# A first stage with other engines for its weights and gate rows, and its first convolution over three banks

### What does this kernel compute?

```python
mod = (silu(c) @ wmod).reshape(8, 6, 1, 128)
sa, ca, ga, sb, cb, gb = (mod[:, i] for i in range(6))
ga = (2 * (ga >= 0) - 1) * maximum(abs(ga), 0.25)      # and gb likewise
h = layernorm(x) * (1 + ca) + sa
q = apply_rope((h @ W_in.T)[..., :128])                # only q of q, k, v is used
zxbcdt = rmsnorm(q, norm_pre_w) @ W_zxbcdt.T           # z 256, xBC 512, dt 4 columns
xBC = silu(causal_conv4(xBC, conv_w) + conv_b)
dt = softplus(dt + dt_bias)
y = ssd(xBC, dt, -exp(A_log)) + D_param * x_ssm
x = x + ga * (rmsnorm(y * silu(z), norm_gated_w) @ W_out.T + q)
h = layernorm(x) * (1 + cb) + sb
x = x + gb * top2_of_8_experts(h)
```

### What does the change do?

Four things change in the first stage. ScalarE instead of VectorE copies the transposed weights (wzT, wdt, hb, woT) and the raw gate rows out of PSUM, ahead of its slots, and takes the exponential of A_log there too. GpSimd instead of VectorE clamps the gate rows, in five steps. The normalisation of a chunk, (x - mean) * rstd, is a `scalar_tensor_tensor` with the rstd broadcast along the row as its second tensor, in place of a `tensor_scalar` with two scalars per partition. The four blocks of the first batch's convolution go to banks 7, 0, 7 and 1 in slots 6 to 11 instead of all to bank 7 in slots 7 to 11. With these the gate columns, the small weight scalings and the statistics of batches 4 and 5 move from slots 0 and 1 to slot 0, and six dummy matmuls ahead of the modulation product become seven behind the weight transposes.

```diff
         wdt = sb("wdt", [P, NH])
+        npwh = sb("npwh", [P, 1])
         woT = sb("woT", [P, NX, P])
...
         a_d, a_xa, a_nm = sem("a_dt"), sem("a_normalised_too"), sem("a_offsets")
-        a_wo = sem("a_gated_weights")
+        a_wo, s_row = sem("a_gated_weights"), sem("gate_row_step")
         a_qg, a_Tq, a_xq = sem("a_q_gated"), sem("a_q_turned"), sem("a_x_plus_q")
...
                 nc.scalar.activation(rstd[:, part], lnv[:, part], ACT.Exp, scale=-0.5).then_inc(s_rs, 1)
+            act.wait_ge(s_mr2, 1)
+            raw = bank[6][0:NB, 0:4 * P].rearrange("p (a d) -> p a d", d=P)
+            nc.scalar.activation(modrow[:, 0:2, :], raw[:, 1:3, :], ACT.Copy)
+            nc.scalar.activation(modrow[:, 2:4, :], raw[:, 0:4:3, :], ACT.Copy).then_inc(s_pra, 1)
             rstds(1, slice(0, NT // 2))
+            npw = cols[:, R_NP:R_NP + 1]
+            act.wait_ge(s_pre, 4)
+            nc.scalar.activation(wzT[:, DI:4 * P], bank[3][:, DI:4 * P], ACT.Copy, scale=npw)
+            nc.scalar.activation(wzT[:, 0:DI], bank[3][:, 0:DI], ACT.Copy, scale=npwh[:, 0:1])
+            nc.scalar.activation(wzT[:, 4 * P:DT0], bank[4][:, 0:DT0 - 4 * P], ACT.Copy, scale=npw)
+            nc.scalar.activation(wdt[:, :], bank[4][:, DT0 - 4 * P:DT0 - 4 * P + NH], ACT.Copy, scale=npw)
+            nc.scalar.activation(hb[:, :], bank[5][:, 4 * P - 3 * NH:4 * P], ACT.Copy).then_inc(s_pra, 1)
+            for k in range(NX):
+                ins = nc.scalar.activation(woT[:, k, :], bank[7][:, k * P:(k + 1) * P], ACT.Copy,
+                                           scale=cols[:, R_NG + k:R_NG + k + 1])
+            ins.then_inc(s_pra, 1)
+            act.wait_ge(s_pra, 4)
+            nc.scalar.activation(negA[:, :], hb[:, NH:2 * NH], ACT.Exp).then_inc(s_pra, 1)
...
             def conv_first(n, j, o):
...
                     if s == 2:
-                        act.wait_ge(s_prd, 14)
+                        act.wait_ge(s_prd, 7)
                     wait(act, a_Tq, s - 2)
...
                                          scale=rstd[:, k:k + 1], bias=nmr[:, k:k + 1]).then_inc(a_xa, 1)
-                if s == 1:
-                    act.wait_ge(s_prd, 12)
-                    nc.scalar.activation(negA[:, :], hb[:, NH:2 * NH], ACT.Exp).then_inc(s_pra, 1)
                 if s == 2:
                     rstds(2, slice(NT // 2, NT))
-                if inside(s - NB, EARLY):
-                    if s == NB:
-                        act.wait_ge(s_prd, 15)
-                    conv_first(s - NB, s - NB, bank[7])
+                if s == 7:
+                    act.wait_ge(s_prd, 8)
+                    conv_first(0, 0, bank[7])
                 if s == 9:
+                    conv_first(1, 1, bank[0])
                     dt_exp(0)
...
                     dt_ln(0)
+                    conv_first(2, 2, bank[7])
             few_slots(NB, 1, 4, phase_a)
+            conv_first(3, 3, bank[1])
             dt_decays(0)
...
+            pool.wait_ge(s_pra, 2)
+            g = modrow[:, 2:4, :]
+            nc.gpsimd.tensor_scalar(modrow[:, 1, :], modrow[:, 1, :], 1.0, None, ALU.add)
+            nc.gpsimd.tensor_scalar(gsign[:, :, :], g, 0.0, 2.0, ALU.is_ge, ALU.mult).then_inc(s_row, 1)
+            pool.wait_ge(s_row, 1)
+            nc.gpsimd.tensor_scalar(gsign[:, :, :], gsign[:, :, :], -1.0, None, ALU.add).then_inc(s_row, 1)
+            pool.wait_ge(s_row, 2)
+            nc.gpsimd.tensor_tensor(gabs[:, :, :], gsign[:, :, :], g, ALU.mult).then_inc(s_row, 1)
+            pool.wait_ge(s_row, 3)
+            nc.gpsimd.tensor_scalar(gabs[:, :, :], gabs[:, :, :], 0.25, None, ALU.max).then_inc(s_row, 1)
+            pool.wait_ge(s_row, 4)
+            nc.gpsimd.tensor_tensor(g, gabs[:, :, :], gsign[:, :, :], ALU.mult).then_inc(s_mr, 1)
             pool.wait_ge(s_ids, 16)
...
                     if s == 4:
-                        pool.wait_ge(s_prd, 13)
+                        pool.wait_ge(s_pra, 4)
                         pool.wait_ge(s_gB, 32)
...
             nc.vector.tensor_tensor(siluc[:, 1, :], siluc[:, 2, :], cols[:, R_C:NR], ALU.mult).then_inc(s_prd, 1)
+            nc.vector.tensor_scalar(npwh[:, :], cols[:, R_NP:R_NP + 1], 0.5, None, ALU.mult)
             for b in range(2):
...
-            def modulation_rows():
...
-            def projection_weights():
...
             def gate_columns():
...
                 dve.wait_ge(s_pre, 5)
-                nc.vector.tensor_copy(mod[:, 2, :], bank[7][:, 2 * P:2 * P + NB]).then_inc(s_prd, 1)
+                nc.vector.tensor_copy(mod[:, 2, :], bank[6][:, 0:NB]).then_inc(s_prd, 1)
...
             def conv_weights():
...
-                dve.wait_ge(s_pra, 2)
+                dve.wait_ge(s_pra, 5)
                 nc.vector.tensor_scalar(negA[:, :], negA[:, :], -1.0, None, ALU.mult)
...
             def normalise(b, xh):
...
                     k = NC * b + c
-                    ins = nc.vector.tensor_scalar(xh[:, c * P:(c + 1) * P], x_sb[:, b, c, :], mv[:, 0, k:k + 1],
-                                                  rstd[:, k:k + 1], ALU.subtract, ALU.mult)
+                    ins = nc.vector.scalar_tensor_tensor(out=xh[:, c * P:(c + 1) * P], in0=x_sb[:, b, c, :],
+                                                         scalar=mv[:, 0, k:k + 1], in1=rstd[:, k:k + 1].broadcast_to([P, P]),
+                                                         op0=ALU.subtract, op1=ALU.mult)
                 return ins
...
             def conv_taps(n, j, o):
...
                 if g == 0:
-                    dve.wait_ge(s_prd, 15)
+                    dve.wait_ge(s_prd, 8)
                 some = slice(g * NT // 2, (g + 1) * NT // 2)
...
                     dve.wait_ge(s_cst2, 16)
-                    modulation_rows()
-                if s == 0:
-                    projection_weights()
-                    for b in (4, 5):
-                        stats(b)
                 if inside(s - 1, NB):
...
                     nc.vector.tensor_tensor(xr, xr, bank[4][:, :], ALU.add).then_inc(a_xq, 1)
-                if s == 1:
+                if s == 0:
                     gate_columns()
                     conv_weights()
+                    for b in (4, 5):
+                        stats(b)
+                if s == 1:
                     for b in (6, 7):
...
                     mean_var(2, slice(NT // 2, NT), NB)
-                if inside(s - NB, EARLY):
-                    conv_taps(s - NB, s - NB, bank[7])
+                if s == 7:
+                    conv_taps(0, 0, bank[7])
                 if s == 8:
...
                 if s == 9:
+                    conv_taps(1, 1, bank[0])
                     dt_poly(0)
...
                     dt_tail(0)
+                    conv_taps(2, 2, bank[7])
             few_slots(NB, 1, 4, phase_a)
...
             dt_head(1)
+            conv_taps(3, 3, bank[1])
             dt_poly(1)
...
                     nc.tensor.matmul(bank[1][:, 0:P], ident, ident, start=True, stop=True)
-            keep_busy(6)
             pe.wait_ge(s_wmod, 16)
...
             pe.wait_ge(s_prd, 5)
+            keep_busy(7)
             nc.tensor.matmul(bank[5][:, 4 * P - 3 * NH:4 * P], ones[0:1, :], small[:, :], start=True, stop=True).then_inc(s_pre, 1)
...
             def conv_proj(n, b, j, o, free):
...
                     mm.then_inc(a_T, 1)
-                if s == 1:
+                if s == 0:
                     pe.wait_ge(s_mr, 1)
-                    pe.wait_ge(s_prd, 13)
-                    nc.tensor.transpose(bank[7][:, 2 * P:2 * P + NB], modrow[:, 2, :], ident[0:NB, 0:NB]).then_inc(s_pre, 1)
+                    nc.tensor.transpose(bank[6][:, 0:NB], modrow[:, 2, :], ident[0:NB, 0:NB]).then_inc(s_pre, 1)
                 if inside(s - 1, NB):
...
                     nc.tensor.matmul(bank[2][:, :], wqrT[:, :], xnT[:, 1 - par, :], start=True, stop=True).then_inc(a_qr, 1)
+                if s == 2:
+                    pe.wait_ge(s_pra, 3)
                 if inside(s - 3, NB):
...
                     nc.tensor.matmul(bank[3][:, :], ones[:, :], sq, start=True, stop=True).then_inc(a_n, 1)
-                if inside(s - NB + 1, EARLY):
-                    n = s - NB + 1
-                    if n == 0:
-                        pe.wait_ge(s_prd, 14)
-                    conv_proj(n, 0, n, bank[7], n)
-                if s == NB + 3:
+                if s == 3:
+                    pe.wait_ge(s_prd, 7)
+                if s == 6:
+                    pe.wait_ge(s_pra, 4)
+                    conv_proj(0, 0, 0, bank[7], 0)
+                if s == 8:
+                    pe.wait_ge(a_ev, NB)
+                    conv_proj(1, 0, 1, bank[0], 0)
+                if s == 9:
+                    pe.wait_ge(a_t1, NB)
+                    conv_proj(2, 0, 2, bank[7], 1)
+                    conv_proj(3, 0, 3, bank[1], 0)
+                if s == 10:
                     decay_sums(0)
...
```

### Where does the old version spend its time?

The page is one execution under the profiler, slowest core; times in us unless marked ns, Lnnn a source line. Parts: engine busy times, 40 slices in busy tenths (PEclk is TensorE's granted clock), DMA queues, the critical chain, the costliest instruction groups (busy, mean ns, idle before and its releaser), DMA issues. The chain is left out here.

```text
span 505.7 us, 10252 instructions
## 1 busy us (share of the span) xinstructions
PE 423.4 (84%) x2694; PEld 345.0 (68%) x2694; DVE 384.7 (76%) x1003; ACT 316.9 (63%) x970; POOL 309.5 (61%) x393
## 2 busy tenths in 40 slices
PE   4489865999999999998856666999999739999992
PEld 3236443576767777776736566899999729999991
DVE  3899578799999999985458598277777617888881
ACT  1268536799999999998755111166666416666660
POOL 1046720499999999999940006777777733555443
PEclk9699876899999999999985977999999959999996
DMA  8699940000101101002103205699888649400000
GB/s 250 172 324 354 363 148 1 1 23 0 44 9 36 41 0 41 18 25 57 49 21 105 84 1 171 170 288 288 275 255 267 197 154 379 153 29 32 33 31 1
DMA packets 49861, 61.82 MB, mean 122 GB/s; under 512 B 5204, under 2 KB 37959, under 8 KB 49812
## 3 DMA queue, kind: packets, MB, share of 16 engines
q1 hardware_dynamic: 41814, 44.13, 27.7%
q0 software_dynamic: 6240, 16.14, 10.1%
q10 hardware_dynamic: 1758, 0.99, 0.7%
HBM read 36.63 MB, written 24.36 MB: 121 GB/s over the span
## 5 line engine op out<-in xcount | busy, mean ns | idle before, releaser
L1523 PE MATMUL bank<-yz,big 128*128 128x128 f32 x624 | 88.4, 287 | 5.7 <-ACT yz L658 4.2
L1523 PEld LDWEIGHTS bank<-yz,big 128*128 128x128 f32 x624 | 79.0, 198 | 10.4 <-ACT yz L658 6.5
L903 DVE SCALAR_TENSOR_TENSOR big<-bank,cwh,big 128x511 f32<-128x511 f32 (+2 forms) x96 | 71.5, 744 | 4.9 <-ACT big L492 2.7
L663 ACT ACTIVATE M4b<-bank,big 128x128 f32<-128x128 f32 x156 | 44.6, 368 | 29.8 <-PE bank L1523 29.8
L663 ACT ACTIVATE M4a<-bank,big 128x128 f32<-128x128 f32 x156 | 44.6, 369 | 29.2 <-PE bank L1523 29.2
L1228 DVE COPY big<-wall 128x644 f32 (+1 forms) x78 | 50.3, 649 | 7.3 <-issue 5.9
L1262 DVE TENSOR_TENSOR bank<-bank,big 128x128 f32<-128x128 f32 x78 | 23.3, 299 | 38.1 <-PE bank L1530 36.2
L1310 PE MATMUL bank<-hold,wzT 128*128 128x512 f32 (+1 forms) x64 | 37.8, 680 | 11.7 <-DVE big L903 11.7
L768 POOL DMA_INDIRECT xbcT<-token_rows,src_ix x17 | 18.1, 1064 | 47.8 <-DVE src_ix L1208 42.9
L1530 PE MATMUL bank<-big,M4b 128*128 128x128 f32 x312 | 41.9, 278 | 0.3 <-ACT M4b L663 0.3
L1530 PE MATMUL bank<-big,M4a 128*128 128x128 f32 x312 | 41.9, 278 | 0.3 <-ACT M4a L663 0.3
(11 more groups left out here) (292 smaller groups left out, 1131.7 us busy)
## 6 DMA issues: line engine op xcount, KB each, us to landing
big<-w SPq DMA_DIRECT2D x39, 256.0 KB
half_summed_rows<-blank SPq DMA_DIRECT2D x1, 3880.0 KB, 14.8
half_summed_rows<-blank SPq DMA_DIRECT2D x1, 3686.0 KB, 16.1
x_sb<-half_summed_rows SPq DMA_DIRECT2D x14, 194.0 KB, 3.9
xbcT<-half_summed_rows SPq DMA_DIRECT2D x13, 194.0 KB, 4.1
x_sb<-x SPq DMA_DIRECT2D x8, 256.0 KB, 6.9
wall<-w SPq DMA_DIRECT2D x1, 2048.0 KB, 10.6
wall<-w SPq DMA_DIRECT2D x4, 512.0 KB, 10.4
```

The source lines that it names most:

```text
L663: ins = nc.scalar.activation(gT[g % 2][:, k * P:(k + 1) * P], bank[g % 2][:, k * P:(k + 1) * P], ACT.Gelu_apprx_tanh, bias=wc[:, g % 3, WB ...
L903: ins = nc.vector.scalar_tensor_tensor(out=acc[j][:, t:T], in0=o[:, 0:T - t], scalar=cwh[:, j, KC - 1 - t:KC - t], in1=acc[j][:, t:T], op0 ...
L1523: mm = nc.tensor.matmul(bank[n % 2][:, k * P:(k + 1) * P], wc[:, n % 3, k * P:(k + 1) * P], xtT[:, n % 2, :], start=True, stop=True)
```

### How fast was the old version?

| | us |
|---|---|
| median of 3 runs | 508.69 (508.3 to 509.98) |
| the profiled execution, its time | 507.59 |
| its span, as the profile counts it | 505.7 |
| PE busy over the span | 423.4 (84%) |
| VectorE busy | 384.7 (76%) |
| ScalarE busy | 316.9 (63%) |
| GpSimd busy | 309.5 (61%) |

### What did the forecast say?

The prediction took later stages to follow VectorE's end in the first stage. Its terms, 3 + 2 + 7 - 1 = 11 us, took 508.7 to 498.0 us, range 494.5 to 503.0.

### Faster or slower?

Run time went down by 1.0%.

| | before | after |
|---|---|---|
| median, us | 508.85 (508.3 to 509.98, 4 runs) | 503.08 (499.73 to 505.32, 4 runs) |
| the profiled execution, its time, us | 507.59 | 502.93 |
| its span, us | 505.7 | 501.1 |
| PE busy, us | 423.4 | 423.1 |
| VectorE busy, us | 384.7 | 380.3 |

The ratio of after to before is 0.9899, with a 95% interval of 0.9865 to 0.9932: the kernel is 5.8 us faster by the medians. That is half of the 11 us that I forecast. It lies 0.08 us above the range (494.5 to 503.0), less than the runs scatter; what missed is the size of the gain.

What follows compares the result with a forecast made beforehand.

Steps and rivals of the forecast that it cites:

- the early part: First stage, start: VectorE gives away gate rows and weight evacuations; the transposition at 31.26 us starts near 28; 3 us gained.
- the steady slots: First stage before 54 us: three normalisations fall from 2.85 to about 0.9 us as two-source operations; four slots give 2 us.
- the tail: First stage from 54 us: three banks and the first convolution two slots earlier remove most of VectorE's 7.2 us idle; 7 us.
- work pushed into full slots: First stage: the convolution's projection and ScalarE pass, moved into slots already full, cost 1 us back.
- my way to slower: First stage: ScalarE's evacuations delay first modulation 4 us, TensorE's lower clock costs 6, half the tail's gain lost; 511 us; slower 0.03.
- later stages follow and simply start earlier: After the first stage: later stages follow VectorE's end, so the whole 11 us gain reaches the kernel's end.

### Why was the prediction wrong?

The kernel got faster, as forecast, but by 5.8 us and not by 11. I had added 3 us for the early part, 2 for the steady slots and 7 less 1 for the tail, and let all of it reach the end; the profiles show 2.2, a loss of 0.2, and 4.9, and of these 6.9 us the medians keep 5.8. The main cause of the gain is the first convolution's move to three banks and earlier slots: with that alone the kernel took 503.14 us, the time of the whole change (503.08, and 502.87 when it was run again), and with everything but that 508.16 us, not to be told from the 508.98 of before.

**The tail: right in its mechanism, too large.** I said that each projection waited for the taps before it in the one bank and blocked the transpositions behind it, and that three banks would give 7 us less 1 for the work pushed into full slots. From the last batch's rotary product to VectorE's last dtA (the product of dt and negA, which ends the tail) the stage took 27.7 us before and 22.8 after: 4.9 us, with the convolution's move alone as well (22.75), and back to 27.7 with only that move undone. The step that was mis-sized counted nearly all of VectorE's idle time (7.2 us of the 24 between 54 and 78 us) as removable. Between these two landmarks VectorE was idle for 7.6 us before and still for 3.6 us after. Other links hold it there: it waits 1.20 us for ScalarE's pass ahead of the second block's taps, and 0.88 us for the last batch's dt columns, which stand in TensorE's list behind a wait of 4.27 us for dtA. That last order came with the change itself, which moved the sums of the decays from slot 11 to slot 10, ahead of these columns; no run tells what it costs. Four small operations of the softplus take 0.52 to 0.77 us beside GpSimd where the same ones take 0.18 to 0.23 us later with GpSimd idle, 1.9 us together; that was so before the change too (2.3 us), and is busy time. The 1 us charged for work pushed into full slots does not show: with the convolution's move alone, first to last rotary product took 32.25 us, against 32.51 before.

**The steady slots: the step that failed.** I read that one-tensor VectorE operations wait for GpSimd and two-tensor ones do not, and credited 2 us. In the trace of before, the two-tensor operations I looked at in the steady slots all read one of their tensors from a PSUM bank. The tail of the same trace held a counterexample: an operation with both tensors in SBUF took 0.68 us beside a GpSimd product that ran from 68.25 to 69.66 us, and 0.22 us with GpSimd idle.
```profile
69.06 0.68 DVE L932 TENSOR_TENSOR hold<-hold 128x64 f32<-128x64 f32 x1
...
79.89 0.22 DVE L932 TENSOR_TENSOR hold<-hold 128x64 f32<-128x64 f32 x1
```
The new normalisation reads both from SBUF, a broadcast column among them, and the three of a slot took 3.0 us where the old form took 2.85; late slots grew from 4.56 to 4.72 us. With the broadcast tensor in a PSUM bank, and no other change to the operation, the three took 0.86 us beside GpSimd. So in the two-tensor form the place of the second tensor decided. The Trainium skill, SBUF — State Buffer, section Who interferes with whom, states that a VectorE instruction with two SBUF inputs contends with a GpSimd instruction that reads SBUF, and that with at most one, outside the modes that use both ports, it does not; the two measurements, 3.0 and 0.86 us, agree. Why the old form, with a single tensor from SBUF, waits as well (2.85 us) no run here shows.

The size was wrong too. Even with that wait gone a slot takes 4.34 us, and TensorE's rows in it show no wait for VectorE. Against the old form it is worth 0.2 us over three slots (13.90 against 14.07 us), the last of which also holds a projection; against a late slot of before (4.56 us), 0.2 us in one. I had added up TensorE's wait of 0.55 us per slot as if nothing stood close behind it.

**The early part: nearly right where I counted it, worth little at the end.** I counted 3 us and expected batch 3's transposition near 28 us; it came at 29.06, 2.2 us earlier than before. The first modulation came later, at 19.79 instead of 17.59 us, as in my way to slower, but ScalarE's copies held up only part of that: without the seven dummies, where the copies started 1.8 us sooner, it came at 19.14, and its transposition had itself started 1.5 us later than before. Batch 3 came at 29.06 in both. How much the early part gives goes with the speed at which TensorE runs the first rotary product: in four of the five other executions with these moves the pair took 1.9 us and that transposition came at 29.1 to 29.3 us; in one, with the old normalisation, the pair took 1.02 us, and it came at 26.87. Whether the old form or chance gave that speed is not shown. Of the 2.2 us the new normalisation then gave about half a microsecond back in the steady slots. With everything but the convolution's move the second stage still started 1.4 us earlier, and the time to the end was 0.998 of before, with an interval (0.9953 to 1.0008) that holds no gain at all.

**That later stages follow and simply start earlier** was wrong for a single execution. In the first profile the second stage started 6.9 us earlier and the last expert product only 4.6; in a second profile of the same program the lead was 6.8 and then 7.0. The difference goes with TensorE's granted clock (0.50 against 0.75 in 250 to 260 us, 0.66 against 0.83 in 280 to 300), which the same program got differently in two executions. By medians the changed kernel is 5.8 to 6.1 us faster, most of the 6.9 us.

### What carries over to other kernels?

Where operations in a row take three times as long beside GpSimd as without it, look at where their tensors lie before changing their form: here a second tensor in SBUF kept the wait, and in PSUM it ended it. Before crediting a removed wait with its whole length, add up the next engine's own work in that slot; here a wait of 0.55 us per slot was worth 0.2 us at most. And a chain through one buffer at a stage's end, where engines stand idle, was worth more than all moves between busy engines ahead of it.

### What did the runs show of the hardware?

The record of the granted clock did not always show TensorE's speed. In the profile of the kernel without the seven dummy matmuls it stands at 1.00 throughout 15 to 32 us, yet the first rotary products of q take 1.91 us a pair, and 1.02 us from 26.5 us on:
```profile
21.28 1.91 PE L1332 MATMUL bank<-xbcT,wqT 128*128 128x512 f32 x2
22.99 1.91 PE L1334 MATMUL bank<-xbcT,wqrT 128*128 128x512 f32 x2
...
26.52 1.02 PE L1334 MATMUL bank<-xbcT,wqrT 128*128 128x512 f32 x2
```
In the profile of the changed kernel the first pair also took 1.91 us, and there the record stood at 0.50 (1.2 of 2.4 GHz) from 21.9 to 23.6 us, so 1.91 us is the time at the slow level. Without the dummies TensorE had done nothing for some 3 us (14.9 to 17.9) before its slots began. The Trainium skill, TensorE: Matmul & The Clock Gate, section Seeing it yourself, warns that the records of this clock have been seen to be unreliable; here the record and the durations disagree.
